# DLRM tower with a three-layer CIN: two more chunks of layer 2 split, four chunks of x in one copy

**Trace summary.** The page is one execution under the profiler, slowest core; times in us unless marked ns, Lnnn a source line. Parts: engine busy times, 40 slices in busy tenths (PEclk is TensorE's granted clock), DMA queues, the critical chain, the costliest instruction groups (busy, mean ns, idle before and its releaser), DMA issues.

```text
span 2571.4 us, 27765 instructions
## 1 busy us (share of the span) xinstructions
PE 2456.9 (96%) x7872; PEld 1477.1 (57%) x7872; DVE 2208.3 (86%) x1873; ACT 1101.8 (43%) x1284; POOL 1750.4 (68%) x1262
## 2 busy tenths in 40 slices
PE   0599899999999999999999999999999999999999
PEld 0355566666666666666666666666666666666643
DVE  1497799999999999999999999999999999999940
ACT  0244344444444444444444444444444444444422
POOL 6667677786777678776777678677767877555210
PEclk9899999999999999999999999999999999999999
DMA  7857666887777677877776788776766788657310
GB/s 209 239 163 227 207 202 183 232 210 211 208 226 215 203 204 208 226 209 215 203 239 199 182 233 217 213 202 221 223 201 199 208 221 228 208 192 229 116 50 0
DMA packets 302381, 513.26 MB, mean 200 GB/s; under 512 B 31481, under 2 KB 67182, under 8 KB 302348
## 3 DMA queue, kind: packets, MB, share of 16 engines
q1 hardware_dynamic: 281420, 505.77, 67.1%
q0 software_dynamic: 20928, 7.12, 2.8%
HBM read 489.05 MB, written 32.06 MB: 203 GB/s over the span
## 4 chain that ended last, share of the span: by engine, by line
PE 89%; POOL 1%; DMA 1%; issue 1%; DVE 1%; ACT 0%; SPq 0%; POOLq 0%; ACTq 0%; DVEq 0%
PE z L864 44%; PE z L826 13%; PE z L827 13%; PE z L831 13%; PE z L887 2%; PE z L961 1%; DMA xroll<-x_transposed 1%; POOL emb L449 1%; DVE p_lo L742 1%; PE tp L820 0%; PE z L949 0%; PE z L951 0%; DVE prod L735 0%; PE z L950 0%; POOL sprod L482 0%
## 5 line engine op out<-in xcount | busy, mean ns | idle before, releaser
L864 PE MATMUL z<-prod,w 128*128 128x512 f32 x2816 | 1306.9, 594 | 0.0
L607 ACT ACTIVATE p_hi<-sprod 128x1024 fp32r<-128x1024 f32 x576 | 588.9, 1022 | 874.6 <-DVE sprod L735 865.5
L826 PE MATMUL z<-p_hi,w_hi 128*128 128x512 f32 (+1 forms) x1536 | 862.6, 562 | 39.8 <-ACT p_hi L590 21.5
L735 DVE TENSOR_TENSOR prod<-z,xbc 128x1024 f32<-128x1024 f32 x704 | 849.8, 1215 | 0.0
L742 DVE TENSOR_TENSOR p_lo<-sprod,p_hi 128x1024 fp32r<-128x1024 f32 x576 | 705.6, 1225 | 128.4 <-ACT p_hi L607 125.7
L864 PEld LDWEIGHTS z<-prod,w 128*128 128x128 f32 x2816 | 534.4, 190 | 450.8 <-issue 398.5
L735 DVE TENSOR_TENSOR sprod<-z,xbc 128x1024 f32<-128x1024 f32 x576 | 709.7, 1232 | 70.6 <-ACT z L574 41.1
L489 POOL TENSOR_TENSOR p_lo<-sprod,p_hi 120x1024 fp32r<-120x1024 f32 x189 | 450.8, 2385 | 432.2 <-ACT p_hi L590 431.3
L449 POOL DMA_INDIRECT emb<-tbl,idx x624 | 596.8, 956 | 193.9 <-issue 172.2
L827 PE MATMUL z<-p_hi,w_lo 128*128 128x512 f32 (+1 forms) x1536 | 609.4, 397 | 0.0
L831 PE MATMUL z<-p_lo,w_hi 128*128 128x512 f32 (+1 forms) x1536 | 516.3, 397 | 12.3 <-POOL p_lo L489 11.9
(11 more groups left out here) (52 smaller groups left out, 328.6 us busy)
## 6 DMA issues: line engine op xcount, KB each, us to landing
xbc<-x_transposed SPq DMA_DIRECT2D x192, 768.0 KB, 11.4
xroll<-x_transposed SPq DMA_DIRECT2D x192, 512.0 KB, 11.0
xbc<-x_transposed SPq DMA_DIRECT2D x192, 512.0 KB, 12.1
xbc<-x_transposed SPq DMA_DIRECT2D x64, 1024.0 KB, 8.7
x_transposed<-xT SPq DMA_DIRECT2D x64, 312.0 KB
xroll<-x_transposed SPq DMA_DIRECT2D x64, 256.0 KB, 13.1
xbc<-x_transposed SPq DMA_DIRECT2D x64, 256.0 KB, 11.8
x<-x_transposed SPq DMA_DIRECT2D x192, 80.0 KB
```

The source lines that it names most:

```text
L607: nc.scalar.activation(p_hi[:, u.buf, :, :], sprod[:, :, :], ACT.Copy).then_inc(hi_ready, 1)
L735: nc.vector.tensor_tensor(out[:, 0:n, :], xk[:, :].unsqueeze(1).to_broadcast([P, n, COLS]), xbc[:, b, c:c + n, :], ALU.mult).then_inc(read ...
L826: nc.tensor.matmul(out, w_hi, hi, start=start, stop=False)
L864: last = nc.tensor.matmul(z[:, :], w[n][:, u.chunk + j - SPLIT_CHUNKS[n], :], prod[:, u.buf, j, :], start=begin and j == 0, stop=end and j ...
```

**Old kernel.**

| what | value |
|---|---|
| device time, median of 3 runs | 2572.46 us (2571.67 to 2573.07) |
| the profiled execution: its own time; its span | 2573.19 us; 2571.4 us |
| PE busy | 2456.9 us, 96% |
| DVE busy | 2208.3 us, 86% |
| POOL busy | 1750.4 us, 68% |
| ACT busy | 1101.8 us, 43% |
| PE in the chain that ended last | 89% |
| in 620 to 1240 us: PE, DVE, POOL, ACT busy | 620.00, 577.25, 467.43, 284.12 us |
| mean granted clock of PE | 0.992 |
| one DVE product, 128x1024 | 1215 to 1232 ns |
| one ACT rounding, 128x1024 and 120x1024 | 1022 and 1051 ns |
| one POOL subtraction, 120x1024 | 2385 ns |

**Task.**

```python
e = jnp.stack([tbl_0[ids[:, 0]], ..., tbl_38[ids[:, 38]]], axis=1)      # (2048, 39, 16)
x0 = xk = e
for idx, (W, b) in enumerate([(w0, b0), (w1, b1), (w2, b2)]):
    z = jnp.einsum('bhd,bkd,hks->bsd', x0, xk, W) + b[None, :, None]
    z = jax.nn.relu(z)
    if idx != 2:
        half = z.shape[1] // 2
        xk = z[:, :half, :]
        direct.append(z[:, half:, :])
    else:
        direct.append(z)
logit = jnp.sum(jnp.concatenate(direct, axis=1), axis=-1)
h = jnp.concatenate([logit, dense_ctx], axis=1)
h = jnp.maximum(h @ W_top1 + b_top1, 0.0)
h = jnp.maximum(h @ W_top2 + b_top2, 0.0)
y = h @ W_top3
```

**Patch.** The unit of layer 2 with chunks 8 and 9, called LENT, is no longer plain but split. DVE still writes its product into the SBUF ring `prod`, and does so as the first unit of UNITS2B; ACT rounds it into `lent_hi`, GpSimd subtracts into `lent_lo`, and PE contracts it as the third unit (before: the second) in three fp32r passes for each chunk. The weights of these chunks move from `w[2]` to `w_hi[2]` and `w_lo[2]`. Chunks 0, 1, 14 and 15 of x move from the double-buffered `xbc` to a single buffer `xone`, loaded once for each tile by `load_one`. Layer 1 takes its units with these chunks last.

```diff
@@ units
-    UNITS2B = [(S, 6, 2), (L, 8, 2), (L, 10, 2), (L, 12, 2)]
-    UNITS1 = UNITS2A + [(S, 6, 2), (L, 10, 2), (S, 8, 2), (L, 12, 2)]
-    LATE = slice(6, 14)
+    UNITS2B = [(S, 6, 2), (L, 10, 2), (L, 8, 2), (L, 12, 2)]
+    UNITS1 = UNITS2A[2:] + [(S, 6, 2), (L, 10, 2), (S, 8, 2), (L, 12, 2)] + UNITS2A[:2]
+    LENT = (L, 8, 2)
+    ONE = (0, 1, 14, 15)
+    EARLY, LATE = (slice(2, 6), slice(16, C1)), slice(6, 14)
+    PAIRED = [c for c in range(C1) if c not in ONE]
...
+    SPLIT_CHUNKS[2] += LENT[2]
@@ buffers
-        xbc = sb("xbc", [P, 2, C1, COLS])
+        xbc = sb("xbc", [P, 2, len(PAIRED), COLS])
+        xone = sb("xone", [P, len(ONE), COLS])
...
+        lent_hi = sb("lent_hi", [P, LENT[2], COLS], fp32r)
+        lent_lo = sb("lent_lo", [P, LENT[2], COLS], fp32r)
@@ sync
+            def load_one(i, t):
+                load_xbc(i, t, slice(0, 2), one_in)
+                load_xbc(i, t, slice(14, 16), one_in)
...
             load_late(0, 0)
+            load_one(0, 0)
...
+                if not (last and t + 1 >= TILES):
+                    sp.wait_ge(plain_ready, done(L, g) + 1)
+                    load_one(i + (t + 1) // TILES, (t + 1) % TILES)
                 if not (last and t + 3 >= TILES):
                     load_x3(i + (t + 3) // TILES, (t + 3) % TILES)
@@ gpsimd
+            def lent_low(g, t, last=False):
+
+                pool.wait_ge(lent_hi_ready, g + 1)
+                buf = lent_unit(g, t, last).buf
+                nc.gpsimd.tensor_tensor(lent_lo[:, :, :], prod[:, buf, :, :], lent_hi[:, :, :],
+                                        ALU.subtract).then_inc(lent_lo_ready, 1)
...
                 multiply(sprod0, 0, sprod0_ready)
                 subtract_high(0)
+                if after_high:
+                    after_high()
                 pool.wait_ge(lo0_ready, S0 * g + 1)
                 multiply(sprod0, 1, sprod0_ready)
...
+                    def low_of_lent():
+                        lent_low(i * TILES + t - 1, (t - 1) % TILES)
...
-                        layer0(i, t + 2, filler, sums)
+                        layer0(i, t + 2, filler, sums, low_of_lent if before or t > 0 else None)
@@ scalar
+            def lent_high(g, t, last):
+
+                u = lent_unit(g, t, last)
+                act.wait_ge(lent_ready, g + 1)
+                if not isinstance(g, int) or g > 0:
+                    act.wait_ge(plain_used, lent_unit(g - 1, (t - 1) % TILES).number + 1 + P_RING)
+                nc.scalar.activation(lent_hi[:, :, :], prod[:, u.buf, :, :], ACT.Copy).then_inc(lent_hi_ready, 1)
...
                     round0(g + 3, t + 3, 0)
+                lent_high(g, t, last)
                 splits = splits_of(g, t, 2, last)
                 round_high(splits)
@@ vector
-            def run(units, b, late=None):
-
-                pending = None
-                for u in units:
+            def run(units, b, late=None, one=None):
+
+                pending, lent = None, [u for u in units if u.lent]
+                for u in lent + [u for u in units if not u.lent]:
+                    if one is not None and u.one:
+                        dve.wait_ge(one_in, one)
+                        one = None
@@ tensor
+                    elif u.lent:
+                        pe.wait_ge(lent_lo_ready, g + 1)
+                        for j in range(u.chunks):
+                            ch = u.chunk + j
+                            high_passes(z[:, :], w_hi[n][:, ch, :], w_lo[n][:, ch, :], lent_hi[:, j, :], False)
+                            last = low_pass(z[:, :], w_hi[n][:, ch, :], lent_lo[:, j, :], False)
```

More of the change, by code:

```diff
@@ L149, in cin_tower @@
         dn = xbc[:, 0, 5, 8:8 + BLOCKS * NDENSE].rearrange("p (i n) -> p i n", n=NDENSE)
-        dnT = xbc[0:NDENSE, 0, 6:10, :].rearrange("p a n -> p (a n)")
-        s01 = xbc[:, 0, 10:14, :].rearrange("p a n -> p (a n)")
-        s2 = xbc[:, 0, 14:18, :].rearrange("p a n -> p (a n)")
+        dnT = xone[0:NDENSE, :, :].rearrange("p a n -> p (a n)")
+        s01 = xbc[:, 0, 6:10, :].rearrange("p a n -> p (a n)")
+        s2 = xbc[:, 0, 10:14, :].rearrange("p a n -> p (a n)")
         h1 = xroll[:, 0:4, :]
@@ L184, in cin_tower @@
         late_in = [sem("late_in0"), sem("late_in1")]
+        one_in = sem("one_in")
+        lent_ready = sem("lent_ready")
+        lent_hi_ready = sem("lent_hi_ready")
+        lent_lo_ready = sem("lent_lo_ready")
         sprod0_ready = sem("sprod0_ready")
@@ L215, in cin_tower @@
         X3_LOADS = U0
-        EARLY_LOADS = len([*pieces(0, LATE.start), *pieces(LATE.stop, C1)])
+        EARLY_LOADS = sum(len([*pieces(part.start, part.stop)]) for part in EARLY)
+        ONE_LOADS = len([*pieces(0, 2), *pieces(14, 16)])
         LATE_LOADS = len([*pieces(LATE.start, LATE.stop)])
@@ L235, in used0, with x_rows @@
             return N0 * g + k - 1 if k >= RING0 else N0 * (g - 1) + S0 + k - 1
+        def x_rows(c, n, b):
+            if c in ONE:
+                return xone[:, ONE.index(c):ONE.index(c) + n, :]
+            return xbc[:, b, PAIRED.index(c):PAIRED.index(c) + n, :]
         def done(split, g, *pieces):
@@ L247, in __init__ @@
                 self.late = LATE.start <= self.chunk < LATE.stop
+                self.one = self.chunk in ONE
+                self.lent = layer == 2 and spec == LENT
         def units_of(g, t, piece, last=False):
@@ L260, in units_of, with lent_unit @@
             return out
+        def lent_unit(g, t, last=False):
+            return next(u for u in units_of(g, t, 2, last) if u.lent)
         def first_units():
@@ L312, in load_xbc @@
                     rolled = bass.AP(first.tensor, first.offset, [[row, P], [ROLL * row, n], [1, COLS]])
-                    sp.dma_start(xbc[:, t % 2, c:c + n, :], rolled).then_inc(loaded[t % 2], 16)
+                    sp.dma_start(x_rows(c, n, t % 2), rolled).then_inc(loaded, 16)
             def load_early(i, t):
-                load_xbc(i, t, slice(0, LATE.start), early_in)
-                load_xbc(i, t, slice(LATE.stop, C1), early_in)
+                for part in EARLY:
+                    load_xbc(i, t, part, early_in[t % 2])
+            def load_one(i, t):
+                load_xbc(i, t, slice(0, 2), one_in)
+                load_xbc(i, t, slice(14, 16), one_in)
             def load_late(i, t):
-                load_xbc(i, t, LATE, late_in)
+                load_xbc(i, t, LATE, late_in[t % 2])
             def save_rows(i):
@@ L474, in _, with layer0 @@
             LAST_TILE = (d01[:, TILES - 1, :], d2[:, (TILES - 1) % 2, :])
-            def layer0(i, t, before_low=None, between=None):
+            def lent_low(g, t, last=False):
[3 more added lines that the diff above has]
+                                        ALU.subtract).then_inc(lent_lo_ready, 1)
+            def layer0(i, t, before_low=None, between=None, after_high=None):
                 g = i * TILES + t
@@ L529, in sums @@
                             fold_block(i - 1)
+                    def low_of_lent():
+                        lent_low(i * TILES + t - 1, (t - 1) % TILES)
                     if last and t + 2 >= TILES:
+                        low_of_lent()
                         sums()
@@ L555, in _ @@
             body(BLOCKS - 1, True, False, True)
+            lent_low(LAST, TILES - 1, True)
             fold_tile(BLOCKS - 1, TILES - 1)
@@ L728, in _, with multiply @@
                                         ALU.subtract).then_inc(w_lo_ready, 1)
-            def multiply(u, b):
+            def multiply(u, b, units=1):
                 xk = z0[b] if u.layer == 1 else z1[b]
                 out, ready = (sprod, sprod_ready) if u.split else (prod[:, u.buf, :, :], plain_ready)
+                if u.lent:
+                    ready = lent_ready
                 c, n = u.chunk, u.chunks
                 nc.vector.tensor_tensor(out[:, 0:n, :], xk[:, :].unsqueeze(1).to_broadcast([P, n, COLS]),
-                                        xbc[:, b, c:c + n, :], ALU.mult).then_inc(ready, 1)
+                                        x_rows(c, n, b), ALU.mult).then_inc(ready, units)
             def subtract_high(u):
@@ L756, in run @@
                         dve.wait_ge(plain_used, u.number + 1)
-                    multiply(u, b)
+                    follows = not u.split and any(v.lent and w is u for v, w in zip(units, units[1:]))
+                    multiply(u, b, 2 if follows else 1)
                     if pending is not None:
@@ L766, in run_layer1 @@
                 dve.wait_ge(xk_ready[0], 2 * (g + 1))
-                run(units, b, loads * LATE_LOADS * 16)
+                run(units, b, loads * LATE_LOADS * 16, (g + 1) * ONE_LOADS * 16)
             def step(i, t, last):
@@ L843, in behind, with contract @@
                         self.at += 1
-            def contract(units, z, nth, layer0, ends=False, begins=False):
+            def contract(units, z, nth, layer0, g=None, ends=False, begins=False):
                 for m, u in enumerate(units):
```

(2 more changed lines are left out.)

**Outcome.** Slower: a run takes 3.4% more time than it did.

The changed kernel takes 2659.85 us (median of 4 runs, 2658.74 to 2659.94) against 2572.34 us for the kernel before (4 runs): a ratio of 1.0338, with a 95% interval of 1.0324 to 1.0352. It is 87.5 us slower.

The account below looks back on a forecast made before the run. TensorE was taken to bound the kernel, a tile costing the sum of its matmuls; 2572.5 us less 20 saved plus 3 for late chunks gave about 2555 us, range 2548 to 2568.

Parts of the forecast that it names:

- TensorE's saving: Per tile, six split instructions replace four plain ones on TensorE, saving about 0.31 us, or 20 us over 64 tiles.
- The layout of x: Traffic of x stays the same, and the load order leaves single-copy chunks roughly 20 us to arrive in.
- the step that failed: GpSimd's loop, 33.2 us plus 2.4 and 1.05, becomes about 36.7 us, slipping half a microsecond in two tiles per block.
- a few tenths: ScalarE, held up by roundings, passes chunks 6 and 7 on late once per block, costing 2 to 5 us in all.
- The way to the other side: GpSimd's lateness, up to 2.5 us, hits TensorE through the lent low part in 14 blocks: 35 us, giving 2588 us.
- Throughput: Rival posed for the experiments: GpSimd has too little time for the added work wherever it stands; no chance given.

**Why the prediction was wrong.**

The prediction was 2555 us, in a range of 2548 to 2568. The kernel took 2659.85 us: 87.5 us slower than before, where it was to be faster.

**The main cause.** GpSimd's added subtraction of 2.4 us per tile lengthened a loop through GpSimd, ScalarE and VectorE that had only half a microsecond to spare. In it, GpSimd's first subtraction of layer 0 is followed, by way of the gathers (issues of table reads) behind it, by its third split product. ScalarE rounds this ahead of layer 1, VectorE's layer 1 waits for ScalarE, and behind layer 1 ScalarE makes the rounding that GpSimd's next first subtraction waits for. Before, the loop took 35.98 us and TensorE's tile 36.47; after, the loop took 38.45 us and TensorE's own work 36.17. The block's three tiles with 12 gathers became 39.2, 38.5 and 38.5 us, and a block 153.2 instead of 146.8; over 13 such blocks that is 83 of the 87.5 us. Three measurements stand behind it. With the subtraction cut to 16 of 1024 columns, all waits and matmuls kept, the kernel took 2572.79 us instead of 2659.85. With a dummy subtraction in the same place and chunks 8 and 9 left plain it took 2636.98 us, against 2573.33 without it. And the loop followed the added GpSimd time one for one (the time from the end of layer 0's first subtraction to the start of its second product, less the 0.08 us of before):

| kernel | added GpSimd time | loop | time |
|---|---|---|---|
| before | 0 | 35.98 us | 2572.3 us |
| subtraction of 16 columns | 0.31 us | 36.31 us | 2572.8 us |
| dummy subtraction | 1.85 us | 37.87 us | 2637.0 us |
| the change | 2.48 us | 38.45 us | 2659.9 us |

**TensorE's saving: right.** Four plain instructions against six split ones were to save 0.31 us per tile. Tiles without gathers went from 36.47 to 36.17 us, and in the kernel with the gathers put into GpSimd's idle slots the gather tiles came to 36.17 us as well.

**The layout of x: right.** With the single copy and the new orders alone the kernel took 2573.33 us, ratio 1.0003 to the kernel before; the loads arrive in time.

**GpSimd: the step that failed.** The prediction followed GpSimd from layer 0's first subtraction to the end of the next tile's first product (33.2 us), added the new subtraction (2.4) and ScalarE's rounding (1.05), and called 36.7 us the loop, half a microsecond over TensorE's 36.2. The loop measured 38.45 us, and it lengthened three tiles of a block, not two. The path was wrong: the rounding was taken to follow the product at once, so that the 2.8 us for which GpSimd idled before the first subtraction counted as room for 2.4 us of work. In the trace of the kernel before, that product ended at 1020.44 us and ScalarE began to round it only at 1022.10, right behind its last rounding of layer 1. This had come behind VectorE's layer 1, which had waited for ScalarE, which had waited for GpSimd's third product of layer 0. That wait was there before: ScalarE idled 2.36 us for that product, and VectorE 0.72 us behind it. After, the two were 5.08 and 3.43 us, while GpSimd's 2.8 us of idle time stayed as long as it was. Here the idle time inside the loop was not used up by work added elsewhere in the loop; it moved along with it.

**What was to be a few tenths: the wait came, its cause and size were wrong.** The prediction saw that ScalarE, working in order, could pass chunks 6 and 7 of layer 2 on late once per block, and put 2 to 5 us on the whole kernel. TensorE did wait for them, 1.0 us in each of three tiles of a block, besides 1.3 to 2.0 us in layer 1. But ScalarE's order was not what held them: it began their rounding at 1025.65 us, when VectorE had finished their product at 1025.62. VectorE was late by the loop, and since the change it writes the product of chunks 8 and 9 first. With that order and the whole computation kept, but the gathers moved, neither wait was left: the tiles took TensorE's own 36.17 us.

**The way to the other side.** The 2588 us given for it had the wrong path, GpSimd's new low part late for TensorE by up to 2.5 us per block, and the wrong size. Between 620 and 1240 us the trace after shows no wait of TensorE for that low part. GpSimd's lateness reached TensorE by way of ScalarE's queue and VectorE, in three tiles of a block: 7.6 us per block (153.2 against the 145.6 that TensorE alone needs) where 2.5 were priced.

**Throughput was not it.** In the changed kernel GpSimd was busy 484 of 620 us. Nor did its added work slow VectorE's own operations: a product took 1215 ns and a subtraction 1225 ns, before and after. With the same work, but two gathers of each gather tile moved to where GpSimd idled, the kernel took 2582.98 us. With ten gathers left in the loop in each of the three tiles and the block's other nine in idle slots it took 2561.92 us, 0.45% under the kernel before (0.30% to 0.59%). So a time within the predicted range could be had with this computation, but only with the gathers moved as well.

**The start.** Up to the fourth tile the changed kernel lost 5.6 us, in one traced execution of each kernel. With the layout alone 0.9 us of it was there, with the subtraction of 16 columns 1.3, with two gathers of a tile moved 1.8, and with the last placing of the gathers, which leaves the first block's as they were, 6.8. So most of it seems to hang on the subtraction and on the gathers near it; its waits were not followed.

**What TensorE's busy share hid.** Between 620 and 1240 us TensorE is busy 97% of the time after the change, though a gather tile is 6% longer than its matmuls need. The Trainium skill, in "Perfetto Trace Analysis", section "Identifying the Most-Contended Engine", says that the busy time of matmuls is no good measure of how near TensorE is to its limit, as they are pipelined, and to take, beside a count of the work done, the busy time of the weight loads. The trace agrees: weight loads fell from 379.92 to 366.80 us in this stretch, although a tile has two more of them, while matmul busy time still reads 97%.

**What to carry to other kernels.**

Before adding work to an engine with idle time, follow what ends that idle time backwards: if the chain comes back to the same engine, the loop has a length of its own, and its slack is that of the loop against the bottleneck's tile (here 0.5 us, and 0.2 us against the tile as shortened by the change), not the idle time seen at one wait (2.8 us). The distance between an instruction and its next occurrence, and which part of it changes, gives that length from two rows. Work that has no fixed place, such as the issue of gathers, is better put into the idle slots of the loop than between two of its steps: here that won back the whole loss and 10 us more (2659.85 to 2561.92 us).

**What the runs showed of the hardware.**

GpSimd's subtraction of 120x1024 with both inputs the same tile took 1.89 us, with two different inputs 2.39 us. The Trainium skill, in "GPSIMD Engine Reference", section "3.1 Elementwise — side-by-side cycle accounting", puts an addition of two fp32 tensors of 2048 columns on GpSimd at 1.96 times VectorE's. The traces agree for a subtraction of 1024 columns: 2384 against 1225 ns, or 1.95.

A short subtraction of 16 columns took 0.22 us, and GpSimd waited another 0.21 us ahead of it for ScalarE's rounding, so that a nearly empty operation still lengthened the loop by 0.33 us.
